# Column stage in four passes over all columns, one per channel chunk, with all column weights kept and tiles of 4 columns

**Profiler page.** The page is one execution under the profiler, slowest core; times in us unless marked ns, Lnnn a source line. Parts: engine busy times, 40 slices in busy tenths (PEclk is TensorE's granted clock), DMA queues, the critical chain, the costliest instruction groups (busy, mean ns, idle before and its releaser), DMA issues.

```text
span 544.0 us, 10394 instructions; the slowest of 8 cores (534.5 to 544.0 us)
## 1 busy us (share of the span) xinstructions
PE 440.9 (81%) x3903; PEld 291.2 (54%) x3903; DVE 381.7 (70%) x690; ACT 261.8 (48%) x620; POOL 94.8 (17%) x138
## 2 busy tenths in 40 slices
PE   1679999999998999997899999999868787773000
PEld 0244544455544555453577777777867777773000
DVE  3888998999857888887477777776767676773000
ACT  2357767777775666663566566656631110210000
POOL 1012231222242222201011111111123212100000
PEclk9989999999999999999999999999999887988555
DMA  7447877787554788877598888878999999998998
GB/s 198 132 134 184 227 218 214 219 213 228 157 160 119 207 223 229 223 201 189 138 265 205 229 231 219 209 218 227 257 255 250 237 237 246 250 236 309 362 350 370
DMA packets 118658, 122.06 MB, mean 224 GB/s; under 512 B 6480, under 2 KB 112464, under 8 KB 117584
## 3 DMA queue, kind: packets, MB, share of 16 engines
q1 hardware_dynamic: 89664, 76.65, 51.9%
q10 hardware_dynamic: 28944, 44.75, 28.3%
HBM read 76.55 MB, written 44.83 MB: 223 GB/s over the span
## 4 chain that ended last, share of the span: by engine, by line
PE 60%; DMA 12%; DVE 9%; ACT 5%; issue 3%; ACTq 1%; SPq 0%; DVEq 0%
PE bank L1081 27%; PE pair L1202 12%; PE pair L1066 10%; DMA col_tile<-v_dram 9%; PE pair L1247 4%; PE pair L1100 3%; ACT col_exp L720 2%; DVE xl_mid L804 2%; DMA wv_in<-in_wvT 2%; PE pair L1177 2%; ACT xh_mid L611 1%; DMA v_tile<-v_dram 1%; DVE stats L943 1%; DVE planes L1041 1%; ACTq L596 1%
## 5 line engine op out<-in xcount | busy, mean ns | idle before, releaser
L1202 PE MATMUL pair<-roww,v_tile 128*128 128x192 f16 x864 | 75.4, 246 | 5.9 <-DMA v_tile<-v_dram 3.8
L1202 PEld LDWEIGHTS pair<-roww,v_tile 128*128 128x128 f16 x864 | 71.6, 98 | 11.2 <-DVE roww L1003 4.3
L817 DVE SCALAR_TENSOR_TENSOR v_tile<-bank,v_tile 128x512 f16<-128x512 f32 x72 | 49.2, 684 | 29.2 <-ACT v_tile L656 28.6
L1247 PE MATMUL pair<-colw,col_tile 96*128 96x96 f16 x960 | 55.0, 218 | 14.7 <-issue 10.5
L656 ACT ACTIVATE v_tile<-bank 128x512 f16<-128x512 f32 x72 | 42.5, 591 | 43.4 <-PE bank L1081 42.2
L1041 DVE SCALAR_TENSOR_TENSOR planes<-pair,u_col,planes 128x384 f32<-128x384 f32 x80 | 46.6, 610 | 20.6 <-PE pair L1247 20.2
L1016 DVE SCALAR_TENSOR_TENSOR planes<-pair,u_row,planes 128x384 f32<-128x384 f32 x96 | 55.5, 613 | 6.9 <-PE pair L1202 3.3
L1247 PEld LDWEIGHTS pair<-colw,col_tile 96*128 96x128 f16 x960 | 50.2, 105 | 17.2 <-issue 13.3
L629 ACT ACTIVATE planes<-planes,gbv 128x384 f32<-128x384 f32 x96 | 50.9, 604 | 0.0
L604 ACT ACTIVATE xh<-planes,sc_tab 128x1536 f16<-128x1536 f32 x24 | 37.8, 1576 | 25.2 <-DVE sc_tab L792 25.2
L797 DVE SCALAR_TENSOR_TENSOR xl<-planes,sc_tab,xh 128x768 f16<-128x768 f32 x48 | 46.6, 1010 | 0.7 <-ACT xh L604 0.7
(11 more groups left out here) (145 smaller groups left out, 854.8 us busy)
## 6 DMA issues: line engine op xcount, KB each, us to landing
v_dram<-v_tile SPq DMA_DIRECT2D x72, 256.0 KB, 3.9
col_tile<-v_dram SPq DMA_DIRECT2D x48, 384.0 KB, 17.2
out<-planes ACTq DMA_DIRECT2D x8, 2304.0 KB, 27.9
planes<-in_x ACTq DMA_DIRECT2D x40, 384.0 KB, 4.9
v_tile<-v_dram SPq DMA_DIRECT2D x52, 256.0 KB, 5.6
planes<-in_x SPq DMA_DIRECT2D x32, 384.0 KB, 5.2
x_mid<-in_x ACTq DMA_DIRECT2D x28, 256.0 KB, 4.8
row_exp_dram<-row_st SPq DMA_DIRECT2D x24, 144.0 KB, 4.1
```

Of the source, the lines that this page charges most:

```text
L817: dve.scalar_tensor_tensor(out=v_tile[tile_slot(q)][:, :, 1, :], in0=v_ps[q % 2].rearrange("p (g c) -> p g c", g=CH), scalar=1.0 / P_SCALE ...
L1202: last = pe.matmul(into[:, j * S:(j + 2) * S], v[:, g, half, :], roww[b % 2][:, a, 2 * j:2 * j + 2, :].rearrange("p s n -> p (s n)"), star ...
L1247: last = pe.matmul(c_ps[t % CB][:, r * S:(r + 1) * S], v[:, r, half, :], colw[j % CW][:, a, r * S:(r + 1) * S], start=i == 0, stop=i == 2)
```

**Timings so far.**

| | before |
|---|---|
| time, median of 3 runs | 544.62 us |
| profiled execution, span of the slowest core | 544.0 us (all cores 534.5 to 544.0) |
| TensorE matmul busy | 440.9 us (81%) |
| VectorE busy | 381.7 us (70%) |
| ScalarE busy | 261.8 us (48%) |
| GpSimd busy | 94.8 us (17%) |
| read from and written to HBM by this core | 76.55 MB and 44.83 MB |
| loads of value tiles in the column stage | 48 of 384 KB |
| stores of `out` | 8 of 2304 KB |
| last step of the column average ends | at about 494 us |

**Reference program.**

```python
N, C, H, W = (8, 512, 96, 96)
q = jnp.einsum('nchw,oc->nohw', x, wq) + bq[None, :, None, None]     # 64 channels
k = jnp.einsum('nchw,oc->nohw', x, wk) + bk[None, :, None, None]     # 64 channels
v = jnp.einsum('nchw,oc->nohw', x, wv) + bv[None, :, None, None]     # 512 channels
e_row = jnp.einsum('ncyx,ncyi->niyx', q, k)
e_col = jnp.einsum('ncyx,ncix->niyx', q, k)
e_col = jnp.where(diag, NEG, e_col)
attn = jax.nn.softmax(jnp.concatenate([e_row, e_col], axis=1), axis=1)
a_row, a_col = (attn[:, :w], attn[:, w:])
out = jnp.einsum('niyx,ncyi->ncyx', a_row, v) + jnp.einsum('niyx,ncix->ncyx', a_col, v)
return gamma * out + x
```

**Patch.** The column stage runs over the chunk first and the column block second, so each chunk's plane is complete after its own 24 steps and is stored then, in 6 transfers of 4 row blocks each instead of 2 of 12. The weights of all 24 blocks are made in the first pass, those of one block in each step, two steps ahead of their use, and kept in 24 slots, most of them over the buffers of the row stage. What is left holds 7 slots for value tiles in the first pass and 10 after it, so the tiles are of 4 columns instead of 8; there are 96 loads of 192 KB in the place of 48 of 384 KB. The five slots for exponentials and the work of each step stay as they are.

```diff
@@ -42,7 +42,7 @@
 MID = NB + EXTRA
 LIVE = NB - EXTRA
 VALUE_GROUPS = NB * GR
-OUT_RQ = 12
+OUT_RQ = 4
 
 
 
@@ -50,14 +50,22 @@
 
 
 
-CS = 11
 STEPS = CH * NB
-WIDE = 2
-TILES = STEPS // WIDE
-PAIR = CH * WIDE
+CS_FIRST = 7
+CS = 10
 CE = 5
-CW = 4
 CB = 6
+
+
+def col_slot(t):
+
+    return t % CS_FIRST if t < NB else (7, 8, 9, 3, 4, 5, 6, 0, 1, 2)[(t - NB) % CS]
+
+
+def last_in_slot(t):
+
+    earlier = [u for u in range(t) if col_slot(u) == col_slot(t)]
+    return (earlier[-1] if earlier else None), len(earlier)
 
 
 def mid_group(n):
@@ -155,7 +163,7 @@
         HALVES, PAD, ROWW = CH * BL * 2 * 2, GR * 2 * P * 4, 2 * GR * 2 * S * 2
 
         planes = sb("planes", [P, CH, PX], F32)
-        work = sb("work", [P, (TS * T_BYTES + 2 * HALVES + 2 * ROWW + (2 + CW + 3) * BLOCK) // 4], F32)
+        work = sb("work", [P, (TS * T_BYTES + 2 * HALVES + 2 * ROWW + (2 + 4 + 3) * BLOCK) // 4], F32)
 
         def addr(tensor):
             return nc.lookup_mloc(tensor).addr
@@ -168,7 +176,7 @@
         POS = (0, 2, 1, 3)
         PLANE = [addr(planes) + g * PX * 4 for g in range(CH)]
         COLW_AT = addr(work)
-        RING = COLW_AT + CW * BLOCK
+        RING = COLW_AT + 4 * BLOCK
         SPLIT = RING + TS * T_BYTES
         ROWW_AT = SPLIT + 2 * HALVES
         ROWIN_AT = ROWW_AT + 2 * ROWW
@@ -219,11 +227,16 @@
 
         exp_slots = [COLIN_AT, COLIN_AT + BLOCK, COLIN_AT + 2 * BLOCK, ROWIN_AT + BLOCK, addr(stats)]
         col_in = [at(f"col_in{i}", [S, BL], F32, a) for i, a in enumerate(exp_slots)]
-        colw = [at(f"colw{i}", [S, 2, BL], F16, COLW_AT + i * BLOCK) for i in range(CW)]
-        COL_T = WIDE * L * 2 * P * 2
-        slots = [addr(t) for t in (wv_hi, wv_lo)] + [RING + k * COL_T for k in (5, 0, 1, 2, 3, 4, 6, 7, 8)]
-        assert len(slots) == CS and RING + 9 * COL_T <= exp_slots[3]
-        col_tile = [at(f"col_tile{i}", [S, WIDE * L, 2, P], F16, a) for i, a in enumerate(slots)]
+        COL_T = L * 2 * P * 2
+        weight_slots = [COLW_AT + i * BLOCK for i in range(4)] + [SPLIT + HALVES + i * BLOCK for i in range(8)]
+        weight_slots += [RING + i * BLOCK for i in range(12)]
+        assert len(weight_slots) == NB and SPLIT + HALVES + 8 * BLOCK <= exp_slots[3]
+        assert RING + 12 * BLOCK <= SPLIT
+        colw = [at(f"colw{i}", [S, 2, BL], F16, a) for i, a in enumerate(weight_slots)]
+        slots = [addr(t) + k * COL_T for t in (wv_hi, wv_lo) for k in range(2)]
+        slots += [SPLIT + k * COL_T for k in range(3)] + [exp_slots[3] + k * COL_T for k in range(3)]
+        assert len(slots) == CS and 3 * COL_T <= HALVES and exp_slots[3] + 3 * COL_T <= COLIN_AT + 3 * BLOCK
+        col_tile = [at(f"col_tile{i}", [S, L, 2, P], F16, a) for i, a in enumerate(slots)]
 
         def by_line(ps):
 
@@ -426,12 +439,16 @@
                 sp.dma_start(col_in[i % CE][:, :], col_exp_dram[:, i, :]).then_inc(s_ein[i % CE], 16)
 
             def load_col_tile(t):
-                j, g = divmod(t, CH)
-                if t >= CS:
-
-                    sp.wait_ge(s_cavg, WIDE * (t - CS + 1))
-                sp.dma_start(col_tile[t % CS][:, :, :, :].rearrange("p l h c -> p l (h c)"),
-                             v_cols[g, :, j * WIDE * L:(j + 1) * WIDE * L, :]).then_inc(s_cin[t % CS], 16)
+                g, i = divmod(t, NB)
+                slot, (before, _) = col_slot(t), last_in_slot(t)
+                if before is not None:
+
+                    sp.wait_ge(s_cavg, before + 1)
+                elif t >= NB:
+
+                    sp.wait_ge(s_cwT, NB)
+                sp.dma_start(col_tile[slot][:, :, :, :].rearrange("p l h c -> p l (h c)"),
+                             v_cols[g, :, i * L:(i + 1) * L, :]).then_inc(s_cin[slot], 16)
 
 
             for b in range(NB):
@@ -491,19 +508,13 @@
             sp.wait_ge(s_v, VALUE_GROUPS)
             for slot in range(TS):
                 sp.wait_ge(s_vst[slot], 16 * stores_from(slot, VALUE_GROUPS))
-            for t in range(3):
+            for t in range(5):
                 load_col_tile(t)
 
             sp.wait_ge(s_rw, NB)
             load_col_exp(3)
 
-            sp.wait_ge(s_ravg, CH * (NB - 2))
-            load_col_tile(3)
-            sp.wait_ge(s_ravg, CH * (NB - 1))
-            load_col_tile(4)
-            load_col_tile(5)
-            sp.wait_ge(s_ravg, CH * NB)
-            for t in range(6, TILES):
+            for t in range(5, STEPS):
                 load_col_tile(t)
             for g in range(CH):
                 sp.wait_ge(s_ost[g], STORED)
@@ -669,10 +680,10 @@
                 if i + CE < NB:
 
                     act.dma_start(col_in[i % CE][:, :], col_exp_dram[:, i + CE, :]).then_inc(s_ein[i % CE], 16)
-                if i >= CW:
-
-                    act.wait_ge(s_cavg, PAIR * ((i - CW) // WIDE + 1))
-                act.activation(colw[i % CW][:, 0, :], cw_ps[i % 2], ACT.Copy, scale=g_col[:, 0:1]).then_inc(s_cwhi, 1)
+                if i == 4:
+
+                    act.wait_ge(s_ravg, CH * NB)
+                act.activation(colw[i][:, 0, :], cw_ps[i % 2], ACT.Copy, scale=g_col[:, 0:1]).then_inc(s_cwhi, 1)
 
 
             act.wait_ge(s_wset, 1)
@@ -758,7 +769,7 @@
                 col_weights_hi(i)
             for g in range(CH):
 
-                act.wait_ge(s_ckept, STEPS - PAIR + WIDE * (g + 1))
+                act.wait_ge(s_ckept, NB * (g + 1))
                 for i in range(NB // OUT_RQ):
                     act.dma_start(out_wide[g, i], planes[:, POS[g], i * OUT_RQ * BL:(i + 1) * OUT_RQ * BL])\
                         .then_inc(s_ost[g], 16)
@@ -1006,8 +1017,8 @@
 
             def col_weights_lo(i):
                 dve.wait_ge(s_cwhi, i + 1)
-                dve.scalar_tensor_tensor(out=colw[i % CW][:, 1, :], in0=cw_ps[i % 2], scalar=g_col[:, 0:1],
-                                         in1=colw[i % CW][:, 0, :], op0=ALU.mult, op1=ALU.subtract)\
+                dve.scalar_tensor_tensor(out=colw[i][:, 1, :], in0=cw_ps[i % 2], scalar=g_col[:, 0:1],
+                                         in1=colw[i][:, 0, :], op0=ALU.mult, op1=ALU.subtract)\
                     .then_inc(s_cwlo, 1)
 
             def keep_row_average(b, g):
@@ -1034,15 +1045,14 @@
 
             dve.wait_ge(s_rkept, CH * NB)
             for t in range(STEPS):
-                pair, g, part = t // PAIR, t % PAIR // WIDE, t % WIDE
-                j = WIDE * pair + part
+                g, j = divmod(t, NB)
                 dve.wait_ge(s_cavg, t + 1)
                 columns = planes[:, POS[g], :].rearrange("p (y x) -> p y x", x=S)[:, :, j * L:(j + 1) * L]
                 dve.scalar_tensor_tensor(out=columns, in0=c_ps[t % CB].rearrange("p (l n) -> p n l", l=L),
                                          scalar=u_col[:, 0:1], in1=columns, op0=ALU.mult, op1=ALU.add)\
                     .then_inc(s_ckept, 1)
-                if g < 2 and part and pair + 1 < NB // WIDE:
-                    col_weights_lo(WIDE * (pair + 1) + g)
+                if t + 2 < NB:
+                    col_weights_lo(t + 2)
 
 
         @block.tensor
@@ -1238,17 +1247,16 @@
                     pe.wait_ge(s_rkept, CH * NB)
                 if g == 0:
                     pe.wait_ge(s_cwlo, j + 1)
-                if part == 0:
-                    wide = t // WIDE
-                    pe.wait_ge(s_cin[wide % CS], 16 * (wide // CS + 1))
-                v = col_tile[t // WIDE % CS][:, part * L:(part + 1) * L, :, :]
+                slot, (_, uses) = col_slot(t), last_in_slot(t)
+                pe.wait_ge(s_cin[slot], 16 * (uses + 1))
+                v = col_tile[slot]
                 for r in range(L):
                     for i, (half, a) in enumerate(((0, 0), (0, 1), (1, 0))):
                         last = pe.matmul(c_ps[t % CB][:, r * S:(r + 1) * S], v[:, r, half, :],
-                                         colw[j % CW][:, a, r * S:(r + 1) * S], start=i == 0, stop=i == 2)
+                                         colw[j][:, a, r * S:(r + 1) * S], start=i == 0, stop=i == 2)
                 last.then_inc(s_cavg, 1)
-                if g < 2 and part == 0 and pair + 1 < NB // WIDE:
-                    turn_col_weights(WIDE * (pair + 1) + g)
+                if t + 2 < NB:
+                    turn_col_weights(t + 2)
 
 
 # ---- launch: one image per core; the host only lays the weights out with the input channel first ----
```

**Predicted.** The DMA engines were taken to bound the kernel from about 411 us on. The sum was 544.6 - 3 (gap) - 6 (stores) - 3 (packets) + 4 (loading ahead) + 4 (exponentials), about 541 us, range 527 to 553.

**Effect.** Run time went up by 2.5%.

The changed kernel takes 558.42 us (median of 4 runs, 557.01 to 559.47) against 544.62 us (median of 3) for the kernel before in the same session. The ratio is 1.0252, with a 95% interval of 1.0222 to 1.0281. Forecast were 541 us, and 553 at most. The profiled execution has a span of 557.7 us on its slowest core.

The account below looks back on a forecast made before the run.

Parts of the forecast that it names:

- What bounds the stage: From about 411 us to the end: the DMA engines, not an engine, bound the kernel; the change moves the same bytes.
- The first pass: Column stage: exponentials through five slots take about 1.6 us a step against 1.37 us; some 4 us lost over 19 blocks.
- its way to a slower kernel: First pass: exponentials keep their 9.5 us, 2.5 us a step, engines idle; about 17 us more, 555 us; slower: 0.31.
- The gap before the store: Between last loads and first stores: DMA engines under-used (0.82); the overlap gives back about 3 us.
- Faster stores beside loads: Early stores: three of four planes (14.2 MB) go at some 430 instead of 356 GB/s, saving about 6 us.
- Small packets: Column-stage loads: packets of 2 KB instead of 4 KB should cost nothing and may win 3 us.
- Fewer tiles loaded ahead: Before the column stage: 1.3 MB loaded ahead instead of 2.3 MB; 4 us of loads move behind the row stage.

**Why the prediction was wrong.**

**What bounds the stage: right.** The forecast said that from about 411 us on the DMA engines and not a compute engine bound the kernel, and that the change moves the same bytes. From 400 us to the end, before and after, a core moves 40.2 and 40.3 MB in 135.8 and 135.5 us of busy DMA time (means of the cores in the profiled executions). The loss is time in which the DMA engines had nothing to do: 3.1 us before and 20.1 after. The step that failed is that the compute side would keep them supplied.

**The main cause of the slower time** is that two parts of the change leave the DMA engines without work: the weights of all 24 blocks made within the first 24 steps, with the queue of loads behind them, and the plane-by-plane store. With the weight work taken out of the first pass (all its bytes still loaded, two blocks' weights used throughout), the three new slots used last and the stores held back to the end, the kernel took 544.2 us, the same as the kernel before (544.1). How the slowest core's time divides between the two depends on the one removed first. With the new slots used last, taking out the weight work alone brought the ratio from 1.027 to 1.016, about 6 us, and the DMA engines' empty time up to 450 us from 9.5 to -0.2 us (below zero as shares can pass 1). With late stores, the same step brought it from 1.021 to 1.000, about 11 us, slot order included. Holding the stores back brought 1.025 to 1.021, about 2.5 us and not clear of the noise, with the weight work in place, and 1.016 to 1.000, about 8.5 us, without it. The mean over the eight cores divides more evenly: holding the stores back was worth 5.3 us with the weight work and 5.4 without it, and taking the weight work out 6.8 and 8.5.

**The first pass: the step that failed most.** The forecast gave it 4 us, for exponentials that come late through their five slots, at 1.6 us a step, and 4 more for fewer tiles loaded ahead; its way to a slower kernel was the same wait grown to 2.5 us a step. The pace was about as guessed, 1.37 us on a core at full clock and 1.74 us on the slowest, at 0.50. But its cause was another: the exponentials landed in 3.5 us, and on no core did TensorE wait for them longer than 0.9 us in all. The way of the weights set it: transposition, ScalarE, VectorE, the step, and the next transposition, 2.73 us for two steps at full clock, through two banks. Before, 24 blocks took this way during 96 steps; now they take it during the first 24. At the half clock TensorE itself is nearly full, busy 3.36 of 3.47 us, and the cores with the lower clock had about 5 us more of empty DMA time than the two that kept full speed (12.7 against 7.8). Doing a third less matmul work in that pass didn't help (ratio 1.032): the steps then waited for the weights, and the clock was at 0.50 on all cores from 420 us on. And a second thing was overlooked in the diff: the load for step 24 waits for all 24 transpositions, in an ordered queue, so that for 7 us the DMA share was 0.09. Alone this cost little: with the slots in another order the share rose from 0.34 to 0.64, mean of the cores from 430 to 440 us, and the kernel still took 559.1 us. Together, first pass and stretch made 13.2 us more of empty DMA time up to 450 us, where the forecast had 8.

**The gap before the store: forecast to go (3 us), and it grew.** The last plane can be stored only after the last step. While earlier planes are stored, the loads get part of the engines and TensorE waits for each tile; when those stores end, the remaining tiles land in a burst and TensorE has several steps left, on many cores at the lower clock. On the slowest core the share was 0.15 for the 5 us around the last step. The empty time after 450 us went from 4.9 to 8.7 us, and with the stores held back it was 4.5.

**Faster stores beside loads (6 us): not there.** Forecast were 430 GB/s for overlapped stores, 27 per DMA engine (at that rate 14.2 MB save 6.9 us, not 6). They went at 19.3 on the slowest core, slower than alone (22.0); the loads beside them were faster (18.0, against 16.8 alone), and the sum came out 2.5 us worse than the prices of each alone. Over the five kernels profiled with early stores that loss is 1.2 to 4.6 us, mean of the cores. The mistake was to take a rate near that of stores on a core whose neighbours are done for the one that they reach beside loads: before, the stores ran at 347 to 358 GB/s while all cores stored, and at 393 and 400 GB/s only in the last 13 us, as other cores ended. The Trainium skill has figures for both in "HBM Reference", section "Specifications (TRN2)": about 358 GB/s a core when both cores of a memory domain stream and about 425 for one alone. The trace of before agrees with the first and comes near the second.

**Small packets (3 us gained): right in size, on a poor basis.** The forecast compared about 15 GB/s per DMA engine for 4 KB packets with 16.7 for small ones. The 15 was read on the slowest core, which had the lowest rate; over the eight cores 4 KB packets went at 16.2 in the mean and 2 KB packets at 16.8, which for 18.9 MB is an estimated 2.6 us. In the kernel before with only the tiles and slots changed, the busy time fell by 1.4 us, no more than executions differ by.

**Fewer tiles loaded ahead (4 us charged): right in size, but offset.** In that same kernel the empty time up to 450 us grew by 4.3 us. Cheaper packets and less empty time later paid for it: ratio 0.998, with 1 inside the interval.

**What stays open.** On the slowest core holding the stores back was worth 8.5 us without the weight work and 2.5 with it, though 5.4 and 5.3 in the mean of the cores; what spreads the cores so was not isolated. Nor was the price of loads and stores side by side isolated from the spread between executions. Why TensorE's clock fell before 430 us on six of eight cores, and only later on two with the same pauses, isn't explained either, nor what the first pass would cost at full clock throughout.

**What to carry to other kernels.**

Where the DMA engines bound a stage, compare the bytes and their busy time first: if both stay, a change can only add or remove empty time, so look for the stretches where the compute side's pace, not its sum, falls behind the loads. Work that is done once and kept is still work with a pace: if it moves from the whole stage into its first quarter, the time that its dependency chain takes per step must be shorter than the transfers of a step. And a load that waits for the end of that work holds up every load behind it in its queue. Storing early on the same DMA engines hid nothing here, and its last piece still waited for the last step.

**What the runs showed of the hardware.**

- Loads of a 96-partition tile with 2 KB packets ran at 16.8 GB/s per DMA engine (mean of the cores; 15.9 to 17.5), those with 4 KB packets at 16.2 (15.0 to 16.8). The smaller packets were not the dearer ones here.
- Stores beside loads went at 18.8 GB/s per DMA engine in the changed kernel, alone at 22.0 in the kernel before, while the loads beside them went at 17.7 against 16.8 alone (means of the cores).
- Less matmul work in the first pass went with a lower clock: 0.50 on all eight cores from 420 to 450 us with 8 matmuls a step, against a mean of 0.92 to 0.94 from 410 to 440 us on two cores with 12. With 12 matmuls and no transpositions it was 0.50 on all eight from 420 to 430 us.
- TensorE stayed at a granted clock of 0.50 from 410 to 441 us on the slowest core of the changed kernel while it was busy 96% of the time.
